# Output projection, residual, scaling and router logits of the first layer in one software pipeline; the second expert weights split on GpSimd during routing

**Profile.** How to read it: one execution, slowest core, us unless ns; L and a number is a source line. 1 busy time by engine, 2 the same in 40 slices (tenths; PEclk the granted TensorE clock), 3 DMA queues, 4 the chain that set the end, 5 groups by cost and what they waited for, 6 DMA issues and landing times. The chain is left out here.

```text
span 3401.6 us, 63393 instructions
## 1 busy us (share of the span) xinstructions
PE 2729.3 (80%) x16332; PEld 1619.0 (48%) x16333; DVE 1966.6 (58%) x4600; ACT 1625.9 (48%) x2553; POOL 959.6 (28%) x1653
## 2 busy tenths in 40 slices
PE   8699999999977449995399959688888887718887
PEld 5333333333324438874388724344444444415554
DVE  3488888888845353335533354576667754556641
ACT  3277777777754433333333334366666663302212
POOL 1411111111126115541155444322222213403333
PEclk9699999999995569995599979799999996759999
DMA  6501010010013102214022166111111104322331
GB/s 168 168 20 24 14 25 19 19 25 13 19 40 113 56 16 69 68 58 149 14 69 68 59 174 183 44 26 25 31 26 30 25 10 121 119 92 70 99 100 61
DMA packets 365685, 215.08 MB, mean 63 GB/s; under 512 B 284782, under 2 KB 345842, under 8 KB 364791
## 3 DMA queue, kind: packets, MB, share of 16 engines
q1 hardware_dynamic: 231224, 106.71, 11.8%
q10 hardware_dynamic: 116416, 54.53, 5.5%
q0 software_dynamic: 17920, 52.46, 4.9%
HBM read 129.20 MB, written 85.98 MB: 63 GB/s over the span
## 5 line engine op out<-in xcount | busy, mean ns | idle before, releaser
L339 ACT ACTIVATE att_pr<-att_S 128x1024 f32<-128x1024 f32 (+1 forms) x896 | 836.1, 941 | 427.5 <-ACTq L346 424.4
L379 DVE TENSOR_REDUCE att_mparts<-att_S 128x2 f32<-128x1024 f32 x640 | 777.1, 1225 | 169.1 <-DVEq L375 165.2
L255 PE MATMUL att_S<-att_qT,att_kT 64*128 64x512 f32 (+3 forms) x1792 | 430.0, 472 | 46.4 <-PEq L250 42.1
L271 PE MATMUL att_OP<-att_pr,att_vn 128*32 128x512 f32 (+3 forms) x3584 | 451.1, 564 | 1.0 <-PEq L265 0.7
L243 PE MATMUL att_S<-att_kT,att_qT 64*128 64x512 f32 (+3 forms) x1792 | 391.0, 430 | 74.1 <-PEq L237 62.7
L255 PEld LDWEIGHTS att_S<-att_qT,att_kT 64*128 64x128 f32 x1792 | 175.0, 184 | 471.9 <-issue 460.7
L179 POOL COPY att_vn<-att_raw 128x256 f32<-128x256 f32 x64 | 25.4, 396 | 1148.6 <-POOLq L178 1148.6
L243 PEld LDWEIGHTS att_S<-att_kT,att_qT 64*128 64x128 f32 x1792 | 188.0, 190 | 173.0 <-issue 167.1
L385 DVE CUSTOM_DVE_ANT_0 att_unused<-att_S,att_mask 128x128 f32<-128x128 f32 (+3 forms) x512 | 228.3, 488 | 69.9 <-DVEq L375 69.9
L1067 POOL DMA_INDIRECT experts_xs<-scaled,ffn_source x144 | 140.2, 974 | 353.2 <-SPq L1060 163.5
L1164 DVE COPY experts_y<-experts_Y 128x256 f32<-128x256 f32 x144 | 61.2, 425 | 223.3 <-DVEq L1163 223.3
(11 more groups left out here) (291 smaller groups left out, 4913.0 us busy)
## 6 DMA issues: line engine op xcount, KB each, us to landing
qkv<-qkv_y ACTq DMA_DIRECT2D x64, 384.0 KB, 3.4
att_raw<-qkv SPq DMA_DIRECT2D x96, 256.0 KB, 3.3
rows<-post_rows ACTq DMA_DIRECT2D x32, 384.0 KB, 2.7
ffn_w<-in_w ACTq DMA_DIRECT2D x12, 1024.0 KB
ao<-att_aon SPq DMA_DIRECT2D x32, 256.0 KB, 2.8
post_at<-ao SPq DMA_DIRECT2D x64, 128.0 KB, 3.1
scaled<-rms_zs SPq DMA_DIRECT2D x64, 128.0 KB, 1.7
rms_rows<-mixed SPq DMA_DIRECT2D x32, 256.0 KB, 3.6
```

The costliest lines, as they stand in the source:

```text
L255: mm=pe.matmul(S[:,b,h,f:512],kT[r,s,kt*128:kt*128+128],qT[r,s,c*512+f:c*512+512],start=True,stop=not diag)
L271: mm=pe.matmul(OP[32*j:32*j+32,f:512],vn[:,s,kt,h,:],pr[:,n%4,h,f:512],start=kt<2,stop=g in last_groups,skip_group_check=True)
L339: nc.scalar.activation(pr[:,n%4,:,f:512],S[:,ring["e",n],:,f:512],ACT.Exp,scale=exp_scale).then_inc(s_free[ring["e",n]],1)
L379: nc.vector.tensor_reduce(mparts[:,s,:,2*qt+half],S[:,b,:,0:width(qt,half)],AX.X,ALU.max).then_inc(end,1)
```

**Timings so far.**

| | us |
|---|---|
| median of 3 runs | 3411.65 (3403.93 to 3411.71) |
| the profiled execution | 3403.33, span 3401.6 |
| busy in the span: TensorE | 2729.3 (80%) |
| VectorE | 1966.6 (58%) |
| ScalarE | 1625.9 (48%) |
| GpSimd | 959.6 (28%) |

**Computes.**

```python
# after attention over 16 heads: out is [4096, 256]
x  = x + layernorm(out @ w_out)              # eps 1e-5; kept as x1
z  = layernorm(x)                            # eps 1e-5
for _ in range(2):
    zn = z * rsqrt(mean(z*z) + 1e-6) * norm_w
    macro = softmax(zn @ w_macro.T)          # 4 groups, the best two are taken
    micro = softmax(einsum('td,ged->tge', zn, w_micro))   # 2 experts a group, the best one
    z = z + sum of the two chosen experts, weighted       # silu(zn @ w1.T) @ w2.T, F = 512
x  = x + layernorm(z)
```

**Change tried.**

`post_gate` takes the place of `attn_post` and of the first `rms_logits` in layer 0. It is unrolled over the 32 tiles, with the stages of one tile 0 to 12 steps apart on the engines. The scaled rows are computed from the centred residual rows with a root of their own, taken from the same mean and variance; z is still written. All logits gather in one PSUM bank and are copied once. The store of x1 moves from ScalarE's to SyncE's queue. The split of the second expert weights moves into `route`, on GpSimd, eight pieces of a cast and a subtraction. The branch `last` of `post_gate` is not called; the second layer and the second loop keep their functions. The diff, without the declarations of semaphores:

```diff
@@ -781,18 +781,209 @@
 GR,PER=4,2
 LG=GR+GR*PER
 
-def rms_logits(nc,tag,z,rstd,lg,zs_d,held,combined=None,prepare=None):
+def tile_of(ap,n):
+    return ap[128*n:128*n+128,:]
+
+def post_gate(nc,tag,ao,w_d,x_in,ident_d,x_out=None,z=None,gate=None,bias_d=None,g_d=None,b_d=None,cent_d=None,rows_d=None,scores=None):
...
+        w=m.sb("w",[128,KC,DIM]); half=m.sb("half",[128,2])
+        RL=8; at=m.sb("at",[128,RL,DIM]); xt=m.sb("xt",[128,RL,DIM]); aT=m.sb("aT",[128,2,DIM])
+        RY=3; RT=4; s1=m.sb("s1",[128,RT,STAT]); s2=m.sb("s2",[128,RL,STAT]); t_=m.sb("t",[128,RT,DIM])
+        centred=m.sb("centred",[128,RT,DIM]); nT=m.sb("nT",[128,2,DIM])
+        T=m.ps("T",[128,2,512]); Y=m.ps("Y",[128,RY,512]); T2=m.ps("T2",[128,2,512]); SC=m.ps("SC",[128,512])
...
+            lg,zs_d,held=gate; ident,proj,gm=held[0:3]; COLS=LG; NCONST=16; SECOND=(1.0+RMS_EPS,RMS_EPS*LN_EPS)
+            xo=m.sb("xo",[128,RL,DIM]); zs=m.sb("zs",[128,RL,DIM]); zs_kept=[m.sem(f"zs_kept{i}") for i in range(RL)]
+        def x_of(n): return rows[:,n%RL,2] if last else xo[:,n%RL]
+        def n_of(n): return rows[:,n%RL,0] if last else zs[:,n%RL]
+        def tiles(n,*lags): return (n-k if 0<=n-k<NT else None for k in lags)
+        with nc.Block() as block:
+            @block.sync
+            def _(sp):
+                sp.dma_start(w[:],w_d.rearrange("(k p) n -> p k n",p=128)).then_inc(consts,16)
+                if last:
+                    sp.dma_start(ident[:],ident_d).then_inc(consts,16)
+                    for dst,s in ((gm,g_d),(bm,b_d)):
+                        sp.dma_start(dst[:],s.partition_broadcast(128)).then_inc(consts,16)
+                    sp.dma_start(bias[:],bias_d.rearrange("(o d) -> o d",o=1)).then_inc(consts,16)
+                    sp.dma_start(proj[:],cent_d.rearrange("(k p) n -> p k n",p=128)).then_inc(consts,16)
+                for n in range(NT+12):
+                    new,x,k=tiles(n,0,9,12)
+                    if new is not None:
+                        b,u=new//TILES,new%TILES
+                        sp.wait_ge(a_free,1).then_inc(a_free,-1)
+                        sp.dma_start(at[:,new%RL].rearrange("p (g c) -> p g c",g=GROUPS),ao[b*GROUPS:b*GROUPS+GROUPS,u*128:u*128+128,:].rearrange("g p c -> p g c")).then_inc(a_loaded[new%RL],16)
+                        sp.wait_ge(x_free,1).then_inc(x_free,-1)
+                        sp.dma_start(xt[:,new%RL],tile_of(x_in,new)).then_inc(x_loaded[new%RL],16)
+                    if x is not None and not last:
+                        sp.wait_ge(x_ready,1).then_inc(x_ready,-1)
+                        sp.dma_start(tile_of(x_out,x),xo[:,x%RL]).then_inc(x_stored[x%RL],16)
+                    if k is not None:
+                        sp.wait_ge(n_keep,1).then_inc(n_keep,-1)
+                        if last:
+                            sp.wait_ge(x_normal,1).then_inc(x_normal,-1)
+                            sp.dma_start(tile_of(rows_d,k),rows[:,k%RL].rearrange("p i d -> p (i d)")).then_inc(x_stored[k%RL],16)
+                        else: sp.dma_start(tile_of(zs_d,k),zs[:,k%RL]).then_inc(zs_kept[k%RL],16)
+            @block.gpsimd
+            def _(pool):
+                nc.gpsimd.memset(half[:],-0.5).then_inc(half_done,1)
+                pool.wait_ge(half_done,1)
+                for n in range(2,NT+5):
+                    y,x=tiles(n,2,5)
+                    count=0
+                    if y is not None:
+                        pool.wait_ge(var1,1).then_inc(var1,-1)
+                        nc.gpsimd.tensor_tensor(s1[:,y%RT,10:11],s1[:,y%RT,8:9],half[:,0:1],ALU.pow).then_inc(pool_done,1); count+=1
+                    if x is not None:
+                        pool.wait_ge(var2,2).then_inc(var2,-2)
+                        nc.gpsimd.tensor_tensor(s2[:,x%RL,10:12],s2[:,x%RL,8:10],half[:],ALU.pow).then_inc(pool_done,1); count+=1
+                    pool.wait_ge(pool_done,count).then_inc(pool_done,-(count))
+                    if y is not None: nc.gpsimd.tensor_scalar(s1[:,y%RT,12:13],s1[:,y%RT,6:7],s1[:,y%RT,10:11],-1.0,ALU.mult,ALU.mult).then_inc(rstd1,1)
+                    if x is not None:
+                        if last: pool.sem_inc(root_given,1)
+                        nc.gpsimd.tensor_scalar(s2[:,x%RL,12:13],s2[:,x%RL,6:7],s2[:,x%RL,10:11],-1.0,ALU.mult,ALU.mult).then_inc(rstd2,1)
+            @block.tensor
+            def _(pe):
+                pe.sem_inc(a_free,RL); pe.sem_inc(x_free,RL); pe.sem_inc(y_free,RY); pe.sem_inc(n_turned,RL); pe.sem_inc(centred_free,RT)
+                pe.wait_ge(consts,NCONST)
+                if last: pe.wait_ge(half_done,2)
+                for n in range(NT+9):
+                    new,p,s,k=tiles(n,0,1,9,7)
+                    if new is not None:
+                        pe.wait_ge(a_loaded[new%RL],16).then_inc(a_loaded[new%RL],-16)
+                        for c in range(KC):
+                            mm=pe.transpose(T[:,new%2,128*c:128*c+128],at[:,new%RL,128*c:128*c+128],ident[:])
+                        mm.then_inc(t_full,1)
+                    if p is not None:
+                        pe.wait_ge(aT_ready,1).then_inc(aT_ready,-1)
+                        pe.sem_inc(a_free,1)
+                        pe.wait_ge(y_free,1).then_inc(y_free,-1)
+                        for c in range(KC):
+                            mm=pe.matmul(Y[:,p%RY,0:DIM],aT[:,p%2,128*c:128*c+128],w[:,c,:],start=c==0,stop=c==KC-1 and not last)
+                        if last: mm=pe.matmul(Y[:,p%RY,0:DIM],ones[:],bias[:],start=False,stop=True)
+                        mm.then_inc(y_full,1)
+                    if s is not None:
+                        pe.wait_ge(nT_ready,1).then_inc(nT_ready,-1)
+                        pe.sem_inc(n_turned,1)
+                        for c in range(KC):
+                            mm=pe.matmul(SC[:,COLS*s:COLS*s+COLS],nT[:,s%2,128*c:128*c+128],proj[:,c,:],start=c==0,stop=c==KC-1)
+                        if s==NT-1: mm.then_inc(sc_full,1)
+                    if k is not None:
+                        pe.wait_ge(n_ready,1).then_inc(n_ready,-1)
+                        pe.sem_inc(n_keep,1)
+                        if not last: pe.sem_inc(centred_free,1)
+                        for c in range(KC):
+                            mm=pe.transpose(T2[:,k%2,128*c:128*c+128],n_of(k)[:,128*c:128*c+128],ident[:])
+                        mm.then_inc(t2_full,1)
+            @block.scalar
+            def _(act):
+                nc.scalar.preload_act_table(ACT.Exp)
+                for stored in x_stored: act.sem_inc(stored,16)
+                if not last:
+                    for kept in zs_kept: act.sem_inc(kept,16)
+                    act.sem_inc(x_normal,RL)
+                for n in range(NT+8):
+                    y,x,k,new=tiles(n,3,6,8,0)
+                    if y is not None:
+                        act.wait_ge(rstd1,1).then_inc(rstd1,-1)
+                        nc.scalar.activation(t_[:,y%RT],Y[:,y%RY,0:DIM],ACT.Identity,bias=s1[:,y%RT,12:13],scale=s1[:,y%RT,10:11]).then_inc(t_ready,1)
+                    if x is not None:
+                        act.wait_ge(rstd2,1).then_inc(rstd2,-1)
+                        nc.scalar.activation(rows[:,x%RL,1] if last else z[:,x,:],x_of(x),ACT.Identity,bias=s2[:,x%RL,12:13],scale=s2[:,x%RL,10:11]).then_inc(x_normal,1)
+                        if not last:
+                            act.wait_ge(centred_ready,1).then_inc(centred_ready,-1); act.wait_ge(n_turned,1).then_inc(n_turned,-1); act.wait_ge(zs_kept[x%RL],16).then_inc(zs_kept[x%RL],-16)
+                            nc.scalar.activation(zs[:,x%RL],centred[:,x%RT],ACT.Copy,scale=s2[:,x%RL,11:12]).then_inc(n_ready,1)
+                    if k is not None:
+                        act.wait_ge(t2_full,1).then_inc(t2_full,-1)
+                        nc.scalar.activation(nT[:,k%2],T2[:,k%2,0:DIM],ACT.Copy).then_inc(nT_ready,1)
+                    if new is not None:
+                        act.wait_ge(t_full,1).then_inc(t_full,-1)
+                        nc.scalar.activation(aT[:,new%2],T[:,new%2,0:DIM],ACT.Copy).then_inc(aT_ready,1)
+            @block.vector
+            def _(dve):
+                V=nc.vector
+                if last:
+                    V.memset(ones[:],1.0).then_inc(half_done,1)
+                dve.wait_ge(consts,NCONST)
+                issued=0; x_made=0; centred_made=[]
+                for n in range(2,NT+7):
+                    y,x,new,k=tiles(n,2,5,4,6)
+                    if new is not None:
+                        dve.wait_ge(t_ready,1).then_inc(t_ready,-1)
+                        dve.sem_inc(y_free,1)
+                    if y is not None:
+                        dve.wait_ge(y_full,1).then_inc(y_full,-1)
+                        V.bn_stats(s1[:,y%RT,0:6],Y[:,y%RY,0:DIM]).then_inc(dve_done,1); issued+=1
+                        y_sums=issued
+                    if x is not None:
+                        dve.wait_ge(dve_done,x_made)
```

(113 more changed lines are left out.)

**After the run.** The kernel now needs 2.2% less time.

The median fell from 3409.24 us (3403.93 to 3411.71, 4 runs) to 3333.02 us (3330.74 to 3338.1, 4 runs): a ratio of 0.9781, with 0.9762 to 0.9799 as the 95% interval.

A forecast was written before the change was run, and what follows sets the result against it. It took waits between engines and TensorE's low clock as bounds: 172.7 us becomes about 128 us (106 plus draining and lags), saving about 45 us, with 3 us allowed for VectorE being disturbed: 3370 us, range 3350 to 3393 us.

The forecast's parts named there:

- the pace of the joint step: Merged first-layer projection and logits: TensorE, 110.4 us of work or 3.45 us a tile, taken as 3.3 us for 32 tiles.
- VectorE's 2.2 us a tile: Joint step: VectorE, without 9.8 us of splitting, needs about 70.3 us, below TensorE's load.
- the prediction's 128 us: First transpose to logits: 106 us for 32 tiles, nine draining steps of about 2 us, a few us for lags.
- imperfect lags: Joint pipeline: a few us added to the 106 us and the draining steps.
- two bounds: Both old stages: order of waits between engines, and TensorE at a low granted clock (0.61 and 0.50).
- a slower stream would hold the clock down: Joint step: a denser stream should be granted a little more clock, so 3.3 us a tile rather than 3.45 us.
- The draining steps: End of the joint pipeline: nine steps of about 2 us after the 32 tiles.
- The split: Beside 66 us of routing: eight parts on idle GpSimd, 27.4 us, should be hidden.
- the allowance for VectorE being disturbed: Routing, beside the split on GpSimd: 3 us allowed.
- The other side: Joint step held by waits at 4.4 us: 41 steps, 180 us, kernel about 3425 us; slower was given 0.02.

**Why the prediction was right in direction and wrong in size.**

**The main cause.** The change saves 76 us (3409.24 to 3333.02 us) because two stages, which took 172.7 us from the first transpose to the copy of the logits, became one of 86.0 us. Of the 86.6 us, 33 come from the new form of the projection, whose step per tile fell from 3.07 to 2.06 us: with it, and the scaling and logits still behind it as a stage of their own, the stretch was 139.5 us and the kernel took 3366.95 us, against 3403.66 us for the kernel before beside it. The other 53 come from joining: done in time in which the engines were idle, the second stage's work lengthens the step only from 2.06 to 2.21 us, and a stage of its own, some 67 us with its start, is gone. Against this stand 16.5 us lost in routing, where the split of the expert weights now runs on GpSimd: without the split routing fell from 84.9 back to 68.7 us and the kernel to 3316.73 us.

**The step that failed.** The prediction let TensorE set the pace of the joint step, at 3.45 us a tile from its busy time at the low clock, shortened to 3.3 us for a slightly better clock. Busy time at a low clock is not the work that has to be done: at the 0.98 granted after the change, TensorE was busy 54.68 of 69 us, which is 1.75 us of each step of 2.21 us. One more transpose per tile on TensorE changed the stretch by nothing (86.0 us), one more VectorE instruction made it 92.2 us. The pace is that of VectorE: by the runs with one and three more of its instructions it needs an estimated 2.12 us a tile, and some 0.1 us is left for waits. The sum had VectorE's 2.2 us a tile in it, as a load that would not matter; taken as the pace, with the same allowances for draining and lags, it gives some 92 us (an estimate from 70.3, 18 and about 4 us). The measured 86.0 us are 9.3 us from the first transpose to the first residual addition, 31 steps of 2.21 us, and 8.1 us from the last addition to the copy of the logits. With steps of 3.3 us they would be 119.7 us, so the pace makes 34 us of the 42 us that the prediction's 128 us were too long; the rest is one step more and its few us for imperfect lags.

**What bounded the kernel before.** The prediction named two bounds, the order of waits between engines and the low clock. In the projection neither set the pace. With four more transposes per tile, whose results nothing reads, the old loop was granted a clock of 0.95 instead of 0.61, and its step went only from 3.07 to 3.03 us. The step was VectorE's: in the kernel before, 1.80 us of work and 1.19 us of waits for results that VectorE itself had just written make a step of 2.99 us, and the product that it reads next had ended 0.83 us earlier. The new form puts instructions of another tile into these waits; with it alone VectorE was busy 79% of the projection instead of 58%, and after the joining 91%. That these waits and not the other parts of the new form brought the 33 us is read from the traces, and no run changed them alone. What bounded the stage of the logits, at a clock of 0.50, was not tested.

**That a slower stream would hold the clock down** was the thought behind the 3.3 us. It fell too: with three more VectorE instructions per tile the joint pipeline ran at 3.04 us a step, as slowly as the old loop, and the clock was 0.83 over 20 us near its start and then 1.00 for 60 us. What keeps it low in the old loop and high here these runs do not settle.

**The draining steps** were put at nine of 2 us; from the last addition to the logits it was 8.1 us, even at a clock of 0.50. The 9.3 us before the first addition had no term of their own; the two together, 17.4 us, lie near the 18 us by chance.

**The split.** The prediction put the splitting of the second expert weights beside routing, on GpSimd. Its length was forecast right (27.4 us) and so was that it ends before routing does. That it is hidden was wrong: the allowance for VectorE being disturbed was 3 us, and it cost 16.5 us. While GpSimd subtracts two SBUF tensors (2.34 us), a VectorE instruction on two SBUF tensors that takes 0.29 us alone takes 2.37 us, and routing is one chain of such small instructions. Beside a cast of GpSimd, instructions with one input fared differently: a reduction kept its 0.37 to 0.38 us, a scaling of 128x32 took 0.82 us and a cast 0.66 us, against 0.18 and 0.29 us without the split. The Trainium skill, in "SBUF — State Buffer", section "SBUF: two separate sides", says that VectorE and GpSimd share a pair of ports as an exclusive lock, held for the whole instruction, which a VectorE instruction with two SBUF inputs also needs; the trace agrees with 2.37 us beside 2.34 us. The rows of before could not show this cost, because GpSimd was idle throughout routing.

**Two misses against each other.** The stretch came out 42 us shorter than forecast, and routing lost 13.5 us more than allowed. So the time lies nearer the forecast than the mechanism does, by luck.

**The other side.** That the joint step would be held at the 4.4 us of the second layer's version did not come about: it was 2.21 us.

**What to carry to other kernels.**

Where no engine is full, do not take the busiest one's time as the pace of a merged loop. Look at what each engine waits for, its own results included, and see whether the new order fills those waits. Then take the largest work per step, TensorE's at the clock that the merged loop may be granted (0.98 here). Putting independent work into idle time was cheap here (0.15 us a tile for a whole stage). Work moved to an engine that looks idle has to be checked for what it shares: 27.4 us of GpSimd work on SBUF cost 16.5 us beside a stage in which VectorE is a chain of small instructions on SBUF.

**What the runs showed of the hardware that was not expected.**

- A VectorE instruction on two SBUF tensors waits out a whole GpSimd subtraction: 0.29 us became 2.37 us, and the profile shows the wait as busy time (VectorE's share of routing rose from 43.37 of 66 us to 60.33 of 82.70 us, for nearly the same instructions, 112 and 113).
- More work for TensorE was free in the old loop: four transposes more per tile raised the granted clock of the old projection from 0.61 to 0.95, and the kernel took 3408.53 us against 3408.27 us, a single run each.
- VectorE's waits for its own results took 1.19 of 2.99 us in a step of the old loop, in pieces of 0.14 to 0.56 us.
